# Graph-network kernel: two-pass radix sort with other digit widths, a later wait and place scatters moved

### What does this kernel compute?

```python
src = randint(25000, 0, 100000)
dst = (100000 * uniform(25000) ** 2)        # then sorted; src is permuted alongside
x = layernorm(x + L0(x, src, dst, edge_weight))   # emb = segment_sum(weight * emb[src], dst), three hops
x = layernorm(x + L1(x, node_type, edge_type, src, dst, ...))
x = layernorm(x + L2(x, src, dst))
x = layernorm(x + L3(x, edge_index, W1, b1, W2, b2))
```

### What does the change do?

Four things: the low digit has 8 bits and not 9, so the first pass has 256 bins and not 512, and the second 391 and not 196. In `put`, the wait for the group that used this buffer last stands behind the eight comparisons, ahead of the copy into the buffer; before it stood ahead of them. Of the 200 place scatters 110 are issued beside the first counting and 90 beside the second, none in a scatter block. The pieces of the ScalarE queue are split 15, 30, 5 and 25 over the four blocks, and `facts_complete` moves from the second counting block to the second scatter block.

```diff
-        LOW_BITS = 9
+        LOW_BITS = 8
         BINS = 1 << LOW_BITS
         HIGH_BINS = (N >> LOW_BITS) + 1
...
-        PLACED_COUNTING, PLACED_A_BODY = 125, 3
+        PLACED_FIRST = 110
...
-                        if places_beside:
-                            place_edges(gp, gp.to_reg(N - 1), 0, PLACED_COUNTING)
+                        if places[1]:
+                            place_edges(gp, gp.to_reg(N - 1), *places)
...
                         act.wait_ge(loaded, 16 * len(fields) if first_pass else 16)
-                        if facts:
-                            facts_complete(act)
                         extend_rows(act, *pieces[0:2])
...
+                        if facts:
+                            facts_complete(act)
                         extend_rows(act, *pieces[1:3])
...
-                        if places_beside:
-                            bound_node = gp.to_reg(N - 1)
-                            for i in range(BODIES):
-                                for s in range(2):
-                                    send(s)
-                                t = PLACED_COUNTING + i * PLACED_A_BODY
-                                place_edges(gp, bound_node, min(t, NT), min(t + PLACED_A_BODY, NT))
-                        else:
-                            with gp.Fori(0, BODIES) as i:
-                                for s in range(2):
-                                    send(s)
+                        with gp.Fori(0, BODIES) as i:
+                            for s in range(2):
+                                send(s)
...
-                        def put(s, tile):
+                        def put(s, tile, behind=None):
                             for j in range(TG):
...
                                 dve.wait_ge(dve_done, ch.n if j == TG - 1 else ch.n - 1)
+                            if behind is not None:
+                                dve.wait_ge(sent[s], 64 * behind + 64)
                             V.tensor_copy(moved[s][:], rec[:, bass.ds(tile, TG), :])
...
                             for s in range(2):
-                                dve.wait_ge(sent[s], 64 * i + 64)
-                                put(s, i * (2 * TG) + (2 + s) * TG)
+                                put(s, i * (2 * TG) + (2 + s) * TG, i)
...
-        radix_phase("ra", (src, dst, weight), 0, BINS, None, rec_low, 0, (0, 14, X_PIECES),
-                    places_beside=True)
+        radix_phase("ra", (src, dst, weight), 0, BINS, None, rec_low, 0, (0, 15, 45),
+                    places=(0, PLACED_FIRST))
         radix_phase("rb", None, 0, HIGH_BINS, rec_low, rec_src, 1,
-                    (X_PIECES, X_PIECES + 10, X_PIECES + TAB_PIECES), facts=True)
+                    (45, X_PIECES, X_PIECES + TAB_PIECES), places=(PLACED_FIRST, NT), facts=True)
```

More of the change, by code:

```diff
@@ L406, in place_edges, with radix_phase @@
                     .then_inc(placed, 16)
-        def radix_phase(tag, fields, key, bins, load, target, target_row, pieces=(0, 0, 0), places_beside=False,
+        def radix_phase(tag, fields, key, bins, load, target, target_row, pieces=(0, 0, 0), places=(0, 0),
                         facts=False):
```

### What does the profiler show before the change?

How to read it: one execution, slowest core, us unless ns; L and a number is a source line. 1 busy time by engine, 2 the same in 40 slices (tenths; PEclk the granted TensorE clock), 3 DMA queues, 4 the chain that set the end, 5 groups by cost and what they waited for, 6 DMA issues and landing times. The chain is left out here.

```text
span 5450.1 us, 69662 instructions
## 1 busy us (share of the span) xinstructions
PE 2734.6 (50%) x12793; PEld 1769.3 (32%) x12793; DVE 3633.0 (67%) x13264; ACT 2186.8 (40%) x4741; POOL 3182.4 (58%) x3077
## 2 busy tenths in 40 slices
PE   0000000077788687555554888888833377771111
PEld 0000000044455454333332444444422255551111
DVE  6767655466788787555554888888857677763333
ACT  0000000055566566333333666666645466651111
POOL 5676526655555454777775443433246577767776
PEclk9855555599999999777776999999955599995555
DMA  4565131022466788666663444443435555552222
GB/s 72 104 125 106 9 9 3 14 72 75 119 168 167 139 161 150 126 120 122 116 123 79 114 109 107 115 109 107 96 92 158 134 166 168 167 153 77 83 86 71
DMA packets 865338, 584.89 MB, mean 107 GB/s; under 512 B 191758, under 2 KB 776045, under 8 KB 865224
## 3 DMA queue, kind: packets, MB, share of 16 engines
q1 hardware_dynamic: 545578, 390.64, 24.9%
q0 software_dynamic: 118400, 140.40, 15.8%
q10 hardware_dynamic: 201296, 53.20, 6.3%
HBM read 377.65 MB, written 264.73 MB: 118 GB/s over the span
## 5 line engine op out<-in xcount | busy, mean ns | idle before, releaser
L1555 POOL DMA_INDIRECT b_rows<-node_ext,b_stage x400 | 407.3, 1018 | 583.2 <-POOLq L78 459.3
L1221 POOL DMA_INDIRECT h_rows<-e_rows,h_stage x400 | 407.0, 1017 | 249.0 <-POOLq L78 112.9
L344 PE MATMUL ps_dh<-dxT,w1s 128*128 128x512 f32 x784 | 445.7, 697 | 88.0 <-PEq L78 87.9
L353 PE MATMUL ps_do<-w2s,dh 128*128 128x128 f32 x3136 | 406.2, 283 | 0.0
L1237 POOL DMA_INDIRECT node_ext<-h_outr,h_stage_add x200 | 319.0, 1595 | 132.7 <-POOLq L78 80.8
L353 PEld LDWEIGHTS ps_do<-w2s,dh 128*128 128x128 f32 x3136 | 368.8, 193 | 48.0 <-issue 48.0
L331 ACT ACTIVATE dh<-ps_dh,b1s 128x512 f32<-128x512 f32 x392 | 267.8, 686 | 194.3 <-ACTq L78 193.9
L320 ACT ACTIVATE dn<-dx,db,dr 128x128 f32<-128x128 f32 x784 | 322.4, 481 | 22.9 <-ACTq L78 22.4
L1471 POOL DMA_INDIRECT m_got<-layer_rows,m_stage x200 | 199.6, 998 | 204.7 <-DVE m_stage L1458 118.8
L545 POOL DMA_INDIRECT rec_src<-rb_moved,rb_stage x200 | 198.6, 993 | 193.4 <-POOLq L78 135.6
L1221 POOL DMA_INDIRECT h_rows<-node_ext,h_stage x200 | 200.0, 1000 | 158.9 <-POOLq L78 94.7
(11 more groups left out here) (404 smaller groups left out, 9010.4 us busy)
## 6 DMA issues: line engine op xcount, KB each, us to landing
dx<-in_x SPq DMA_DIRECT2D x196, 256.0 KB
out<-dy SPq DMA_DIRECT2D x196, 256.0 KB, 2.1
node_ext<-in_x ACTq DMA_DIRECT2D x50, 1000.0 KB, 8.5
e_rows<-h_outr SPq DMA_DIRECT2D x100, 256.0 KB
h_keep<-keep_src SPq DMA_DIRECT2D x150, 128.0 KB
h_e1r<-e_rows SPq DMA_DIRECT2D x50, 256.0 KB, 4.4
h_e2r<-e_rows SPq DMA_DIRECT2D x50, 256.0 KB, 5.5
layer_rows<-b_normal SPq DMA_DIRECT2D x50, 256.0 KB
```

The lines of the kernel that those rows point to most:

```text
L344: nc.tensor.matmul(ps_dh[c][:], w1s[:, c * D:(c + 1) * D], dxT[s][:], start=True, stop=True)\
L353: last = nc.tensor.matmul(ps_do[:, j * P:(j + 1) * P], dh[s][:, c, j * P:(j + 1) * P], w2s[:, c, :], start=False, stop=(j == TG - 1 and c ...
L1221: gp.indirect_dma_start(rows[s][:, j, :], None, table, bass.IndirectOffsetOnAxis(ap=stage[s][:, j:j + 1], axis=0), bounds_check=bound, oob ...
L1555: gp.indirect_dma_start(rows[par][:, k, j, :], None, node_ext[0:N], bass.IndirectOffsetOnAxis(ap=stage[par][:, k, j:j + 1], axis=0), bound ...
```

### What were the times without the change?

| what | value |
|---|---|
| median of 3 timed runs (range) | 5404.38 us (5399.7 to 5408.49) |
| the profiled execution's own time | 5451.77 us |
| its span in the profile | 5450.1 us |
| first pass: counting block | about 61 to 229 us |
| first pass: scatter block | about 229 to 640 us |
| second pass: counting block | about 640 to 734 us |
| second pass: scatter block | about 734 to 1044 us |
| copies of `x` (pieces 0 to 13, then 14 to 49) | issued at 61.9 to 210.1 us, then 229.9 to 515.5 us |
| last place scatter beside the first counting | issued at 227.0 us |
| busy share of the span: VectorE / GpSimd | 67% / 58% |

### What happened to the run time?

New time over old: 0.9935, so faster.

The changed kernel takes 5369.09 us (median of 4 timed runs, 5367.02 to 5370.98) against 5403.88 us before (4 runs, 5399.7 to 5408.49): ratio 0.9935, 95% interval 0.9918 to 0.9953, or 35 us less. The span of its profiled execution is 5369.3 us, 81 us under the 5450.1 us of before. These two differences do not agree, and that turned out to matter more than any term of the sum. The profiled execution of before (5451.77 us) is none of its four timed ones; that of the changed kernel is one of its four.

What follows compares the result with a forecast made beforehand. It took the first scatter block as a ring of comparisons, scatters and landing, bound after the change by landings, then GpSimd's pace. Terms -113 - 9 + 41 + 6 = -75 us gave 5329 us, range 5300 to 5365 us.

Steps and rivals of the forecast that it cites:

- a body of the first scatter block: First scatter block: 21 bodies at 11.7 us and 4 at 10.4 us, about 298 us with start and end, 113 us less.
- the first counting ends 9 us earlier: First counting block: 110 places end near 204 us, but piece 14 of `x` is issued only near 219 us; 9 us less.
- the second counting grows by 41 us: Second counting block: comparisons at 391 bins take about 110 us plus 12.9 us of loop; 90 places (117 us) fit beside.
- the second scatter block takes 316 us: Second scatter block: 15 bodies at about 13.1 us under the facts, then 10 at 10.3 us; 316 against 310, 6 us more.
- in total -75 us: Whole kernel: the four block terms sum to 75 us less, 5329 us; faster by over 0.2% given 0.94.
- The strongest way to the other side: Scatter blocks: denser scatters land later, first saves nothing, second keeps 15.7 us a body; +58 us, 5462 us; slower given 0.03.

### Why the direction was right and the size wrong

Against a second trace of before, the sort became 43.7 us shorter: 108.1 us less in the first scatter block and 11.1 in the first counting block, 59.7 more in the second counting block and 15.8 more in the second scatter block. The main cause of the 35 us is the first scatter block (399.0 to 290.9 us), and in it the late wait together with the moves. The edits, added one after the other to the kernel before, show it for the whole sort: the late wait alone gave 31.5 us (timed ratio 0.9950); moving the place scatters and splitting ScalarE's copies anew gave 31.2 us more (ratio 0.9896); the other digit widths took 19.0 us back (ratio 0.9935).

The late wait and the moves need each other. With the late wait alone the first scatter block lost only 18 us: with 11 scatters in a body GpSimd fills 378 of the block's 381 us. With everything else of the change in place, putting the wait back early cost 83 us of sort, 54 of them in that block, where VectorE stands still for landings for 145.4 us; that kernel was slower than before (5459.93 us, ratio 1.0087). No run tells the move of the place scatters from the new split of the copies.

Step by step:

- Forecast: a body of the first scatter block costs 11.7 us while pieces of `x` are in flight, then 10.4 us, and the block takes 298 us. It took 290.9 and 291.8 us in two traces. The mechanism and nearly the size were right: 19 bodies under the pieces of `x` averaged 11.3 us, and quiet bodies came 10.46 us apart (one buffer's copy at 460.58 and 471.04 us).
- Forecast: the first counting ends 9 us earlier, and a late piece of `x` closes it. It is 11 us shorter. Two things end almost together there: ScalarE's queue is through at 216.3 us and GpSimd's closing drain at 217.2, and the barrier comes at 217.4; with the second table padded to 512 bins, which leaves this block as it is, the order is the other way round (218.5 and 218.2 us). The last place scatter had ended at 208.2 us; the prediction had nothing for the drain.
- Forecast: the second counting grows by 41 us, and its 90 place scatters, 117 us, fit beside. It grew by 59.5 us against the trace that the prediction had read. This is the term of the sum that was mis-sized, by 18.5 us. The comparisons took the 110 us forecast, but the place scatters took 1264 ns each, not the 1.0 us of before, and beside the comparisons they came every 1.61 us. They ended at 654.8 us, when VectorE had been done for 10 us, and 7.6 us more passed until the barrier. The timeline of the changed kernel shows the stretch end with the last comparison:

```profile
634.88 1.30 POOL L404 DMA_INDIRECT place_tab<-entry_dst,i_out  x1 [0.30 <-issue]
636.49 1.30 POOL L404 DMA_INDIRECT place_tab<-entry_dst,i_out  x1 [0.31 <-issue]
637.26 0.57 DVE L503 TENSOR_TENSOR rb_count<-rb_count 128x391 f32<-128x391 f32 x1 [0.30 <-DVEq L71]
638.10 0.98 POOL L404 DMA_INDIRECT place_tab<-entry_dst,i_out  x1 [0.30 <-issue]
639.39 0.97 POOL L404 DMA_INDIRECT place_tab<-entry_dst,i_out  x1 [0.31 <-issue]
```

- Forecast: the second scatter block takes 316 us, 15 bodies of 13.1 us under the facts, at the pace of the landings, then 10 of 10.3 us. It took 313.1 us, and two errors cancelled. GpSimd set the pace of the whole block: over its 200 scatters the gaps above 0.35 us add up to 3 us. A body took some 12.2 us while the facts were in flight and 11.9 us after them (below, the copy of one buffer in two bodies running), since GpSimd's scatters are stretched here too (1189 ns each). With the 9-bit digits, so 196 bins in this pass, the block took 283.9 us.

```profile
893.26 0.37 DVE L573 COPY rb_moved<-rb_rec 128x16 int32 x1 [0.47 <-DMA rec_src<-rb_moved,rb_stage]
...
905.19 0.37 DVE L573 COPY rb_moved<-rb_rec 128x16 int32 x1 [0.47 <-DMA rec_src<-rb_moved,rb_stage]
```

- Forecast: in total -75 us, so 5329 us. This is the step that failed. The saving was worked out against the blocks of a trace whose execution took 5451.77 us, and was taken from a timed median of 5404. The miss is 40 us (5369 against 5329). Against that same trace the sort fell by 66.3 us (987.9 to 921.6), so the sum itself was 8.7 us off: the 18.5 us of the second counting, less 9.8 us by which the other three blocks came out better. That execution's sort was 22.6 us longer than the sort of a second execution of the same kernel, all of it in longer waits for landed scatters (101.7 and 135.0 us against 90.9 and 123.1); this part is no saving that a timed run can show. The last 8.7 us lie between the 43.7 us of the traces and the 35 us of the medians and stay open. The spans of the first two traces differ by 81 us, near the forecast, but 13 of these lie behind the sort, which the prediction says nothing about. The two numbers for before, 47 us apart, stood in the table ahead of the prediction. The sentence there that a profiled execution is a little longer than a timed one does not account for them: in a second trace of before it took 5414.76 us, where the median was 5415.6.
- The strongest way to the other side, landings slowed as scatters come denser, did not happen: with the scatters denser, a whole body of the first scatter block averaged 11.3 us under the pieces of `x`, so that a buffer came back on average no later than after the 11.4 us read before; and no body of the second block took more than 13.5 us, where 15.7 were feared.

Not settled: the sort gains 44 us by the traces, the timed medians 35 to 37. The medians of before were 5403.9, 5415.4 and 5409.7 us in three sets of runs, a spread of 12 us, more than that gap. Why landings took 23 us longer in one execution was not found either. The granted TensorE clock, a share of 2.4 GHz, is no clue: it was 0.50 between 680 and 900 us in the first trace of before and 1.00 in the second, but in the change's two traces it was 1.00 and 0.50 in the second scatter block, and the block took 313.1 and 311.4 us. TensorE does next to nothing there.

The trade of digits, 8 and 9 bits for 9 and 8, is a loss on its own: with 9 and 8 put back the changed kernel took 5356.20 us (ratio 0.9896 against 0.9935). It moved work off the first scatter block, where VectorE would have been the limit (33.7 us), onto the second pass (24.8 and 29.2 us in its two blocks), where 391-bin comparisons stretch the scatters beside them.

### What carries over to other kernels?

When the profiled execution is well above the timed median, find out first which rows hold the surplus: a saving read in them is not there in the timed runs. A wait for landed transfers belongs at the first instruction that needs the buffer. Before counting on its gain, see how long the issuing engine really pauses: here the same move of a wait gave 18 us of a block in which GpSimd had 11 scatters a body to issue, and 54 us where it had 8 (and the comparisons were shorter too). The duration of a GpSimd scatter is not a constant to carry from one neighbour to another: read it beside the VectorE instruction that it will run with, and at that instruction's length.

### What did the runs show of the hardware?

An indirect scatter that GpSimd issues alone takes 0.97 us and comes every 1.28 us. Beside the comparisons of a counting block, which are VectorE instructions with two SBUF inputs, it is longer, and how much depends on their length. With comparisons of 196 elements (9-bit digits in the changed kernel) it takes 1.01 us and the middle step from one to the next is 1.33 us, with 256 elements (first counting of the changed kernel) 1.12 and 1.40 us, with 391 elements (its second counting) 1.31 and 1.61 us, with 512 elements (table padded to 512 bins) 1.01 and 1.32 us. So the stretch is not monotone in the comparison's length. At 256 elements short and long scatters alternate:

```profile
94.94 1.28 POOL L404 DMA_INDIRECT place_tab<-entry_dst,i_out  x1 [0.30 <-issue]
96.52 0.97 POOL L404 DMA_INDIRECT place_tab<-entry_dst,i_out  x1 [0.30 <-issue]
97.80 1.01 POOL L404 DMA_INDIRECT place_tab<-entry_dst,i_out  x1 [0.30 <-issue]
99.11 1.28 POOL L404 DMA_INDIRECT place_tab<-entry_dst,i_out  x1 [0.30 <-issue]
```

The comparisons themselves come every 0.34, 0.41, 0.55 and 0.67 us. At 196, 391 and 512 elements the steps stand near four, three and two of these spacings (1.36, 1.64, 1.34 us), which would fit a scatter held until a comparison ends. At 256 elements they do not: three and four spacings are 1.22 and 1.63 us, and the steps are mostly 1.28, 1.31 and 1.58. The cause stays open. The Trainium skill, page "SBUF — State Buffer", section "SBUF: two separate sides", describes the port pair that VectorE and GpSimd share as an exclusive lock, which a VectorE instruction with two SBUF inputs holds for its whole length against a GpSimd instruction that reads SBUF. If a scatter, whose indices lie in SBUF, is such an instruction, it would by that rule wait for the comparison in progress. The traces agree that the stretch ends with the last comparison (1.30 to 0.97 us at 637 us); that the port is the reason no run here shows, and why comparisons of 391 elements stretch a scatter by 0.34 us and those of 512 by 0.04 does not follow from it.

GpSimd's closing drain lasts well past its last scatter. The last place scatters of the changed kernel's two counting blocks start at

```profile
207.19 0.97 POOL L404 DMA_INDIRECT place_tab<-entry_dst,i_out  x1 [0.30 <-issue]
...
653.81 0.97 POOL L404 DMA_INDIRECT place_tab<-entry_dst,i_out  x1 [0.30 <-issue]
```

and the barriers come at 217.4 and 662.4 us, 9 and 7.6 us after these scatters end. In the first counting of before it was only 2 us (228.0 to 229.9 us), and why was not tested. Whoever moves scatters to the end of a block may pay this too, and the sum should hold it.
